# Low parts of the expert weights made once and loaded a block at a time; two shared-expert groups moved from before the routed experts to after them

## What was changed

The low parts of all eight experts' w1 and w3 are computed once around the routing stage (high parts on ScalarE, subtractions on GpSimd) and stored to an array in DRAM. In the expert stage VectorE no longer makes the low part of a block: the sync queue loads it, 128x1024 float32, into the same ring of four. The constant EARLY goes from 12 to 10: ten shared groups run before the experts, six in the combine. The number of gathers issued ahead follows from that constant.

```diff
-EARLY = 12
+EARLY = 10
+        def store_low(e):
+            sp.wait_ge(split_lo_ok, e + 1)
+            sp.dma_start(w_lo_rows[ds(e * P, P), :], split_lo[e % 2][:, :].bitcast(F32)).then_inc(split_stored[e % 2], 16)
...
+        def split(e):
+            pool.wait_ge(split_hi_ok, e + 1)
+            if e >= 2:
+                pool.wait_ge(split_stored[e % 2], 16 * (e // 2))
+            nc.gpsimd.tensor_tensor(split_lo[e % 2][:, :], columns_of(e), split_hi[e % 2][:, :].bitcast(F32),
+                                    ALU.subtract).then_inc(split_lo_ok, 1)
+
         def rest():
+            pool.wait_ge(attended.all_ld, 16 * 3 * E)
+            for e in range(4):
+                split(e)
             x_low(2)
+            for e in range(4, E):
+                split(e)
             x_low(3)
...
+        def split(e):
+            if e >= 2:
+                act.wait_ge(split_lo_ok, e - 1)
+            nc.scalar.activation(split_hi[e % 2][:, :], columns_of(e), ACT.Copy).then_inc(split_hi_ok, 1)
...
+        for b in range(NB):
+            sp.reg_load(at_reg, w_at[0:1, ds(b, 1)])
+            at = sp.snap(at_reg, min_val=0, max_val=(E - 1) * P)
+            if b >= WR:
+                sp.wait_ge(u_ps, (b - WR + 1) * 2)
+            sp.dma_start(w_lo[b % WR][:, :].bitcast(F32), w_lo_rows[ds(at, P), :]).then_inc(w_lo_ld[b % WR], 16)
...
-                pe.wait_ge(w_lo_ok, b + 1)
+                pe.wait_ge(w_lo_ld[r % WR], 16 * (j * (TURN // WR) + r // WR + 1))
...
-        def w_low(b):
-            dve.reg_load(at_reg, w_at[0:1, ds(b, 1)])
-            at = dve.snap(at_reg, min_val=0, max_val=(E - 1) * P)
-            if b >= WR:
-                dve.wait_ge(u_ps, (b - WR + 1) * 2)
-            dve.wait_ge(w_hi_ok, b + 1)
-            nc.vector.tensor_tensor(w_lo[b % WR][:, :], columns(w_all, at), w_hi[b % WR][:, :].bitcast(F32),
-                                    ALU.subtract).then_inc(w_lo_ok, 1)
...
             if b + 2 < NB:
-                w_low(b + 2)
                 x_low(b + 2, (r + 2) % R)
```

More of the change, by code:

```diff
@@ L104, in __init__ @@
         self.w_at_ok = sem("w_at_ok")
+        self.split_hi = [one(f"split_hi{n}", [P, 2 * F], F32R) for n in range(2)]
+        self.split_lo = [one(f"split_lo{n}", [P, 2 * F], F32R) for n in range(2)]
+        self.split_hi_ok, self.split_lo_ok = sem("split_hi_ok"), sem("split_lo_ok")
+        self.split_stored = [sem(f"split_stored{n}") for n in range(2)]
 @dataclass
@@ L164, in decoder @@
         y_rows = nc.dram_tensor("y_rows", (T * K + NBT * P, D), F32, kind="Internal").ap()
+        w_lo_rows = nc.dram_tensor("w_lo_rows", (E * P, 2 * F), F32, kind="Internal").ap()
         def group_rows(rows, g):
@@ L217, in _ @@
                     rest()
-                    two.sync(sp)
+                    late_x, out_rows_of = two.sync(sp)
+                    late_x()
+                    one.sync(sp)
+                    out_rows_of()
                 @block.gpsimd
@@ L239, in _ @@
                     ahead, run = one.scalar(act)
-                    early, rest = zero.scalar(act, ahead)
-                    first.scalar(act, early)
+                    early, split, rest = zero.scalar(act, ahead)
+                    first.scalar(act, early, split)
                     rest()
@@ L689, in tensor, with scalar @@
         pe.wait_ge(w2s_ld, 16)
-    def scalar(act, early):
+    def scalar(act, early, split):
         act.dma_start(bq_two[:, :].rearrange("a (j d) -> a j d", j=GT),
@@ L795, in last @@
                 take_x2T(*at(5))
+                act.wait_ge(all_ld, 16 * 3 * E)
+                split(0)
+                split(1)
                 early(0)
@@ L802, in scalar @@
         steps(act, step, FIRST, STAGES, last, split_hi)
-        act.wait_ge(all_ld, 16 * 3 * E)
     def vector(dve, early):
@@ L999, in routing, with columns_of @@
     common = m["common"]
+    w_all, w_lo_rows = m["w_all"], m["w_lo_rows"]
+    split_hi, split_lo = common.split_hi, common.split_lo
+    split_hi_ok, split_lo_ok, split_stored = common.split_hi_ok, common.split_lo_ok, common.split_stored
     def sb(name, shape, dt=F32):
         return m["work"].enter_context(nc.sbuf_tensor(name, shape, dt))
+    def columns_of(e):
+        return w_all[:, e, :, :].rearrange("p k f -> p (k f)")
     NK = NT * K
@@ L1087, in rest @@
                 sp.dma_start(x2_all[:, ds(g * GT, GT), :], group_rows(x2_rows, g)).then_inc(all_ld[g // 2], 16)
+                if g < 2:
+                    for e in range(4 * g, 4 * g + 4):
+                        store_low(e)
             for g in range(EARLY, NG):
@@ L1213, in rest @@
                 chunk(n)
+                if 2 <= n - PRE + 2 < E:
+                    split(n - PRE + 2)
                 if 0 <= n - C0 < NC:
@@ L1219, in rest @@
                 ahead(n - EARLY * FC)
-        return chunk, rest
+        return chunk, split, rest
     def vector(dve, ahead):
@@ L1375, in experts @@
     src_tab, dst_tab, w_at = m["src_tab"], m["dst_tab"], m["w_at"]
-    x2_rows, y_rows = m["x2_rows"], m["y_rows"]
+    x2_rows, y_rows, w_lo_rows = m["x2_rows"], m["y_rows"], m["w_lo_rows"]
     xg, gathered = m["xg"], m["gathered"]
@@ L1394, in experts @@
     w_hi = ring("w_hi", [P, 2 * F], F32R, n=WR)
+    y = ring("y", [P, BT, D])
     w_lo = ring("w_lo", [P, 2 * F], F32R, n=WR)
-    y = ring("y", [P, BT, D])
     sg, hT = late.sg, late.hT_of_block
-    w_hi_ok, w_lo_ok, xT_ps, x_hi_ok, x_lo_ok, g_ps, u_ps, sg_ok, h_ok, y_ps, y_ok = (
-        sem(f"e_{n}") for n in "w_hi_ok w_lo_ok xT_ps x_hi_ok x_lo_ok g_ps u_ps sg_ok h_ok y_ps y_ok".split())
+    w_hi_ok, xT_ps, x_hi_ok, x_lo_ok, g_ps, u_ps, sg_ok, h_ok, y_ps, y_ok = (
+        sem(f"e_{n}") for n in "w_hi_ok xT_ps x_hi_ok x_lo_ok g_ps u_ps sg_ok h_ok y_ps y_ok".split())
+    w_lo_ld = [sem(f"e_w_lo_ld{n}") for n in range(WR)]
     LATE_AT = (NB - 2, NB - 1)
@@ L1410, in columns, with sync @@
         return w[:, :, :, :].rearrange("p e k f -> p (e k f)")[:, ds(at * (2 * F // P), 2 * F)]
+    def sync(sp):
+        at_reg = sp.alloc_register("e_lo_at")
+        sp.wait_ge(late.w_at_ok, 1)
+        for n in range(2):
+            sp.wait_ge(late.split_stored[n], 16 * (E // 2))
+        for b in range(NB):
[4 more added lines that the diff above has]
+            sp.dma_start(w_lo[b % WR][:, :].bitcast(F32), w_lo_rows[ds(at, P), :]).then_inc(w_lo_ld[b % WR], 16)
     def gpsimd(pool, between):
@@ L1591, in vector @@
     def vector(dve):
-        at_reg = dve.alloc_register("e_lo_at")
-        def w_low(b):
-            dve.reg_load(at_reg, w_at[0:1, ds(b, 1)])
-            at = dve.snap(at_reg, min_val=0, max_val=(E - 1) * P)
-            if b >= WR:
-                dve.wait_ge(u_ps, (b - WR + 1) * 2)
-            dve.wait_ge(w_hi_ok, b + 1)
-            nc.vector.tensor_tensor(w_lo[b % WR][:, :], columns(w_all, at), w_hi[b % WR][:, :].bitcast(F32),
-                                    ALU.subtract).then_inc(w_lo_ok, 1)
         def x_low(b, r):
@@ L1614, in ahead @@
         def ahead(n):
[L1616 to L1619, removed]
             if -2 <= n:
@@ L1638, in step @@
             if b + 2 < NB:
-                w_low(b + 2)
                 x_low(b + 2, (r + 2) % R)
         return ahead, lambda: steps(step)
-    return Programs(gpsimd=gpsimd, tensor=tensor, scalar=scalar, vector=vector, y_ok=y_ok)
+    return Programs(sync=sync, gpsimd=gpsimd, tensor=tensor, scalar=scalar, vector=vector, y_ok=y_ok)
 def combine(nc, sem, bank, m):
@@ L1699, in store, with late_x, rest @@
             sp.dma_start(group_rows(out_rows, g), res[g % 2][:, :, :]).then_inc(stored[g % 2], 16)
[L1701 to L1716, removed]
+        def late_x():
+            for i in range(2):
+                load_x(i)
+        def rest():
+            LAG = R + 2
+            for i in range(2, 4):
+                load_x(i)
+            for n in range(RING):
+                sp.wait_ge(scattered[n], 16 * BT * len(range(n, NB, RING)))
+            nx = 4
+            for g in range(NG + LAG):
+                if g < NG:
+                    load(g)
+                while nx < LATE and FC * (nx - 1) + 1 < LEAD + 2 * (g - R + 2):
+                    load_x(nx)
+                    nx += 1
+                if g >= LAG:
+                    store(g - LAG)
+            for n in range(2):
+                sp.wait_ge(stored[n], 16 * (NG // 2))
+        return late_x, rest
     def tensor(pe):
```

## The computation

```python
probs = jax.nn.softmax(logits, axis=-1)
top_v, top_i = jax.lax.top_k(probs, K)                  # K = 2
g = jax.nn.silu(jnp.einsum('td,edf->etf', flat, w1_e))
u = jnp.einsum('td,edf->etf', flat, w3_e)
out_e = jnp.einsum('etf,efd->etd', g * u, w2_e)
routed = jnp.einsum('te,etd->td', gates, out_e)
shared = jnp.einsum('nbsf,nfd->bsd', gs * us, w2_s) / w1_s.shape[0]
x = _layernorm(x + 0.5 * shared + 0.5 * routed)
```

## Baseline

| | |
|---|---|
| median of 3 runs | 739.44 us (737.78 to 742.28) |
| profiled execution: time / span | 737.8 / 736.0 us |
| TensorE busy | 663.8 us (90%) |
| VectorE busy | 511.9 us (70%) |
| ScalarE busy | 469.2 us (64%) |
| GpSimd busy | 468.0 us (64%) |
| mean granted TensorE clock | 0.964 |
| DMA | 72.70 MB, mean 99 GB/s |

### One profiled run, no edit

The page is one execution under the profiler, slowest core; times in us unless marked ns, Lnnn a source line. Parts: engine busy times, 40 slices in busy tenths (PEclk is TensorE's granted clock), DMA queues, the critical chain, the costliest instruction groups (busy, mean ns, idle before and its releaser), DMA issues.

```text
span 736.0 us, 16511 instructions
## 1 busy us (share of the span) xinstructions
PE 663.8 (90%) x5112; PEld 621.0 (84%) x5113; DVE 511.9 (70%) x1426; ACT 469.2 (64%) x1434; POOL 468.0 (64%) x471
## 2 busy tenths in 40 slices
PE   4899999978799999999999999999999999999700
PEld 3688888877588887899999999999999999998600
DVE  2689999986999973466556555565556555647995
ACT  4899999963389852365565455455555555646885
POOL 3488888886010147748888777777777777771332
PEclk9899999999989999999999999999999999999955
DMA  8467555553211216211111111121111212227683
GB/s 231 129 203 235 180 181 171 183 174 115 72 31 56 59 51 176 79 30 41 44 41 44 49 51 51 47 54 50 50 54 50 51 48 52 50 78 202 167 234 86
DMA packets 87250, 72.70 MB, mean 99 GB/s; under 512 B 10066, under 2 KB 72410, under 8 KB 87194
## 3 DMA queue, kind: packets, MB, share of 16 engines
q1 hardware_dynamic: 77808, 53.43, 24.7%
q0 software_dynamic: 9088, 18.63, 9.4%
q10 hardware_dynamic: 298, 0.01, 0.0%
HBM read 50.14 MB, written 21.89 MB: 98 GB/s over the span
## 4 chain that ended last, share of the span: by engine, by line
PE 70%; DVE 13%; POOL 5%; ACT 5%; issue 5%; DMA 1%; SPq 0%; POOLq 0%; DVEq 0%; ACTq 0%
PE bank L1516 16%; PE bank L1481 9%; PE bank L1483 9%; PE bank L1482 9%; PE bank L1142 5%; PE bank L547 4%; PE bank L1131 3%; PE bank L1132 3%; PE bank L1133 3%; POOL y_rows L1425 3%; PE bank L542 2%; DVE xg L1820 2%; PE bank L1473 2%; ACT ev L708 2%; PE bank L572 2%
## 5 line engine op out<-in xcount | busy, mean ns | idle before, releaser
L1611 DVE TENSOR_TENSOR s_hT<-s_sg,bank 128x512 f32<-128x512 f32 x142 | 97.7, 688 | 140.3 <-ACT s_sg L1552 80.9
L1425 POOL DMA_INDIRECT y_rows<-e_y,dst_tab x142 | 152.4, 1073 | 50.2 <-issue 42.0
L1417 POOL DMA_INDIRECT xg<-x_rows,src_tab x142 | 145.8, 1027 | 46.3 <-issue 39.6
L1481 PE MATMUL bank<-e_x_hi,e_w_hi 128*128 128x256 f32 x568 | 172.1, 303 | 0.0
L1483 PE MATMUL bank<-e_x_hi,e_w_lo 128*128 128x256 f32 x568 | 160.6, 283 | 0.0
L1482 PE MATMUL bank<-e_x_lo,e_w_hi 128*128 128x256 f32 x568 | 160.5, 283 | 0.0
L1516 PE MATMUL bank<-w,s_hT 128*128 x1136 | 138.2, 275 | 0.0
L1516 PEld LDWEIGHTS bank<-w,s_hT 128*128 128x128 f32 x1136 | 133.0, 192 | 0.0
L1558 ACT ACTIVATE e_y<-bank 128x256 f32<-128x256 f32 x71 | 27.2, 384 | 147.1 <-DMA y_rows<-e_y,dst_tab 111.7
L1482 PEld LDWEIGHTS bank<-e_x_lo,e_w_hi 128*128 128x128 f32 x568 | 109.1, 192 | 0.0
L1481 PEld LDWEIGHTS bank<-e_x_hi,e_w_hi 128*128 128x128 f32 x568 | 108.6, 191 | 0.0
(11 more groups left out here) (170 smaller groups left out, 1453.8 us busy)
## 6 DMA issues: line engine op xcount, KB each, us to landing
yk<-y_rows SPq DMA_DIRECT2D x16, 512.0 KB, 4.3
xT_in<-in_xT_dram SPq DMA_DIRECT2D x16, 256.0 KB, 3.0
x_res<-in_x_dram SPq DMA_DIRECT2D x16, 256.0 KB, 3.2
w_all<-in_L_ffn_w_e_dram SPq DMA_DIRECT2D x16, 256.0 KB, 4.0
c_in<-in_ctx_dram SPq DMA_DIRECT2D x16, 256.0 KB, 2.9
cT_in<-in_ctxT_dram SPq DMA_DIRECT2D x16, 256.0 KB, 3.1
x_rows<-x SPq DMA_DIRECT2D x16, 256.0 KB, 2.4
x2T_cols<-x2T SPq DMA_DIRECT2D x16, 256.0 KB, 2.8
```

Of the source, the lines that this page charges most:

```text
L1417: nc.gpsimd.indirect_dma_start(xg[b % XR][:, t, :], None, x2_rows, bass.IndirectOffsetOnAxis(src_tab[:, i:i + 1], 0)).then_inc(gathered[b ...
L1425: nc.gpsimd.indirect_dma_start(y_rows, bass.IndirectOffsetOnAxis(dst_tab[:, n:n + 1], 0), y[b % R][:, t, :], None).then_inc(scattered[b % ...
L1481: nc.tensor.matmul(at, w_hi[r % WR][:, w], x_hi[r % R][:, :], start=True, stop=False)
L1611: nc.vector.tensor_tensor(hT[par][:, half * HC:(half + 1) * HC, :].rearrange("p c n -> p (c n)"), sg[half][:, :], bank[2 + half][:, :], AL ...
```

## Timing with the edit

Faster: a run takes 0.65% less time than it did.

The changed kernel takes 734.03 us (median of 7 runs, 732.94 to 737.19) against 739.36 us before; the ratio is 0.9935, 95% interval 0.9916 to 0.9953. It is faster, by about half of what was forecast. The profiled execution has a span of 732.2 us (before: 736.0; that execution ran 1.6 us under its kernel's median, so the spans lie closer together than the medians).

The account below looks back on a forecast made before the run. The prediction took TensorE to bound the expert stage and VectorE the combine. Its terms were 739.4 - 20 + 7 + 3 + 1 = 730, set to 729 us for slightly faster GpSimd issue, range 717 to 746.

Parts of the forecast that it names:

- The move takes 20 us out before the experts: Before the experts: eight shared chunks fewer, 2.5 us each, start the experts about 20 us earlier.
- Making the low parts costs about 1 us of the path: After attention: making the low parts costs ScalarE and GpSimd some time, adding about 1 us to the path.
- ScalarE's share of that 1 us: After attention: ScalarE's part in the about 1 us for making low parts, forecast only jointly with GpSimd.
- Fewer gathers ahead: Expert stage: 26 gathers ahead instead of 34 cost GpSimd 10 us, some 7 us fitting its starting wait; 3 us counted.
- that relief: Expert stage: without VectorE's subtractions GpSimd may issue a little faster, so 729 us was said instead of 730.
- VectorE's relief by itself saves no time: Expert stage: VectorE is busy only 59 us of 100, so removing its low-part subtraction alone saves nothing.
- The combine grows by 7 us: Combine, bound by VectorE: two more groups add eight products of 0.683 us and two similar additions, 7 us.
- The way to the other side: Expert stage: 512 KB more a block lengthens indirect DMAs or landings 0.1 us, adding 26 us: 755 us; slower given 0.19.

## Afterwards

### Why the prediction was right about the move and wrong about the low parts

Forecast: 729 us, 10 us less than before. Measured: 734.0 us, 5.3 us less; that is inside the stated range, but a gain of under 1%, to which I had given 0.24. **The main cause of the small gain is that making the low parts lengthened the routing stage, which builds the tables of rows: with GpSimd's eight subtractions taken out, and as many bytes still stored and loaded, the kernel took 727.1 us, 7 us less than the changed kernel.** The move of two groups earned what it should. With all sixteen operations that make the low parts taken out (eight roundings on ScalarE, eight subtractions on GpSimd) the kernel took 726.6 us, 12.8 us less than before, so they spent more than half of that.

- *The move takes 20 us out before the experts.* Right: from the first gather to the experts' start it was 44.6 us before and 22.4 us after, 22.2 us less.
- *Making the low parts costs about 1 us of the path.* This step failed: it cost 7.4 us (734.0 against 726.6 us). I charged this work only to the engines that run it, which had time to spare. But the routing tables are a chain of operations on VectorE, and in this trace five of them that read two inputs from SBUF, cast, or shift integers waited while GpSimd ran an elementwise operation: a 128x128 shift of 0.23 us took 2.34 us, a 128x512 product 2.67 us instead of 0.68 us. The routing stage (VectorE's first comparison to the first gather) went from 82.1 to 89.7 us, and was 82.2 us without the sixteen operations. The low parts alone, with no group moved, made the kernel 10.4 us slower (749.8 us).
- The Trainium skill, "SBUF — State Buffer", section "Who interferes with whom", names this: VectorE with two SBUF inputs, or in a two-port mode (which casts and `tensor_scalar` can enter), contends with GpSimd for a shared pair of ports, and the loser is blocked fully. The trace agrees, also in what is exempt: operations with one input in PSUM kept 0.69 us, and so did the reductions.
- *ScalarE's share of that 1 us.* Small: putting its eight roundings back alone cost 0.5 us (726.6 to 727.1 us), no more than the runs of one kernel differ.
- *Fewer gathers ahead: 10 us more for GpSimd in the expert stage, 7 of them hidden, 3 us of loss.* The mechanism was right and the size low, but it did not apply to this kernel. With the two groups moved and VectorE still making the low part of each block, the expert stage grew from 351.7 to 358.0 us. In the changed kernel it stayed at 351.2 us: without VectorE's 1.23 us subtraction an indirect DMA took 0.98 us of GpSimd on average, against 1.02 us with the groups moved and the subtraction left in (1.06 us before). I gave that relief one microsecond; between these two kernels it was worth 6.8 us of the stage.
- *VectorE's relief by itself saves no time.* Right where no group moves: with the low parts alone the expert stage took 351.2 us, before 351.7 us.
- *The combine grows by 7 us.* It grew by 8.8 us. VectorE's added products and sums are the 7 us (10 operations of 0.68 us). VectorE was also busy only 9.0 to 9.5 us of each 10 between 670 and 700 us (9.9 or more before), where the chain twice passes a load of a late group (4.5 and 4.4 us) that the sync queue issues right behind a load of the combine. What each of those waits costs was not tried alone.
- *The way to the other side: half a megabyte a block slows every indirect DMA or its landing, and GpSimd becomes the pace.* It did not happen so: the DMA share rose from 0.18 to 0.51, and the landing of a gather did take longer (median 2.6 to 3.2 us), but GpSimd's own time for an indirect DMA became shorter and the expert stage no longer.

By stages the span changed by +2.5 us up to the first comparison of the routing tables, +7.6 us in the routing stage, -22.2 us in the last shared chunks, -0.5 us in the experts and +8.8 us in the combine, together -3.8 us. Of the first, 1.4 us stood also in the kernel without the sixteen operations. In both, the granted clock from 150 to 160 us was 0.83, against 1.00 before; whether that is the reason was not tried.

Taken singly, the move alone gave 734.0 us and the low parts alone 749.8 us; together they also give 734.0 us. The low parts pay only where GpSimd limits the experts, about 7 us, and cost as much before them. So in this kernel half of the change, one constant (with one wait), would have had the same time.

### What to carry to other kernels

Spare time on GpSimd is not free where VectorE is the critical chain: before placing an elementwise operation there, list the VectorE operations that run at that time and see which of them read two SBUF operands or are casts or scalar operations, since each can wait out most of a GpSimd instruction (up to 2.2 us each here). Work taken off VectorE can in turn speed up GpSimd, its indirect DMAs included, so price a move by the stage in which each engine's work lands and not by the busy time of the engine that does it. And where two changes come together, time each alone: here one of them cancelled the other's gain.

### What the runs showed of the hardware that I had not expected

An indirect DMA on GpSimd also waits for VectorE. In the expert stage before the change, VectorE's subtraction of the low part and a scatter (start, duration), VectorE first:

```profile
328.26 1.23 DVE L1600 TENSOR_TENSOR e_w_lo<-w_all,e_w_hi 128x1024 fp32r<-128x1024 f32 x1
```
```profile
327.06 0.97 POOL L1417 DMA_INDIRECT xg<-x_rows,src_tab  x1 [0.30 <-issue]
328.34 2.02 POOL L1425 DMA_INDIRECT y_rows<-e_y,dst_tab  x1 [0.30 <-issue]
330.66 0.97 POOL L1417 DMA_INDIRECT xg<-x_rows,src_tab  x1 [0.30 <-issue]
```

The scatter that starts 0.08 us into the subtraction takes 2.02 us instead of about 0.98 us. It is no single case. Of the 234 gathers and scatters from 320 to 640 us before the change, the 169 that started outside a subtraction took 0.97 to 1.01 us, also where a subtraction began during them; of the 65 that started inside one, those that came later in it were stretched less, and the longest took 2.03 us. In the changed kernel, where VectorE has no such subtraction, all 246 took 0.96 to 0.99 us.

That subtraction is a `tensor_tensor` with both inputs in SBUF. In the Trainium skill, "SBUF — State Buffer", section "Who interferes with whom", a probe saw `tensor_tensor` not stall a DMA issued from GpSimd, and the reason given is called an inference; here the measurement differs. Whether it is the reading of the offsets that waits was not tried.
